# Splitting GpSimd's elementwise work into pieces, and a rounding between VectorE and ScalarE, in an attention tower

**Profiler page.** One profiled execution on the slowest core, in us unless ns is written; L12 is line 12 of the kernel. 1 busy time (PEld: TensorE's weight loads), 2 busy tenths in 40 slices (PEclk: granted clock), 3 DMA queues, 4 the chain that ended last, 5 costly groups with the idle time before them and its releaser, 6 DMA issues. The chain is left out here.

```text
span 6517.3 us, 113313 instructions
## 1 busy us (share of the span) xinstructions
PE 5798.6 (89%) x42813; PEld 2966.7 (46%) x42813; DVE 4050.2 (62%) x9254; ACT 3902.5 (60%) x5640; POOL 2154.2 (33%) x1862
## 2 busy tenths in 40 slices
PE   0289999999999999999999999999999999998698
PEld 0134444444444444444444444444444444444465
DVE  7566666666666666666666666666666666664344
ACT  0066666666666666666666666666666666666110
POOL 3313333333333333333333333333333333232200
PEclk9899999999999999999999999999999999999677
DMA  3532233333343322233343333223343333330111
GB/s 116 127 57 58 56 68 69 70 73 79 72 81 73 64 51 60 59 78 67 73 86 69 70 68 62 60 59 65 70 82 73 73 73 66 73 63 8 33 31 34
DMA packets 251871, 434.36 MB, mean 67 GB/s; under 512 B 80094, under 2 KB 125094, under 8 KB 251222
## 3 DMA queue, kind: packets, MB, share of 16 engines
q1 hardware_dynamic: 248277, 421.07, 31.6%
q0 software_dynamic: 3072, 6.30, 0.3%
HBM read 285.95 MB, written 139.02 MB: 65 GB/s over the span
## 5 line engine op out<-in xcount | busy, mean ns | idle before, releaser
L976 ACT ACTIVATE la_prob<-la_score 120x720 f32<-120x720 f32 x4608 | 3252.6, 771 | 1329.8 <-PE la_score L687 1319.6
L1099 DVE TENSOR_REDUCE la_neg_max<-la_job 120x1 f32<-120x360 f32 (+1 forms) x4608 | 2214.4, 524 | 1333.3 <-PE la_job L687 1331.1
L687 PE MATMUL la_out<-la_prob,la_v_aug 120*32 120x360 f32 (+1 forms) x18432 | 1677.2, 482 | 0.6 <-ACT la_prob L976 0.6
L687 PE MATMUL la_job<-la_k_stack,la_q_stack 48*120 48x360 f32 x4608 | 979.2, 386 | 76.9 <-DVE la_hid L1032 28.2
L687 PE MATMUL la_score<-la_q_stack,la_k_stack 50*120 50x360 f32 x4608 | 725.9, 365 | 191.2 <-ACT la_prob L976 190.9
L687 PEld LDWEIGHTS la_job<-la_k_stack,la_q_stack 48*120 48x120 f32 x4608 | 482.9, 180 | 825.1 <-issue 688.5
L687 PEld LDWEIGHTS la_out<-la_prob,la_v_aug 120*32 120x32 f32 (+1 forms) x18432 | 488.3, 110 | 672.7 <-issue 603.9
L687 PE MATMUL la_score<-la_c_stack,la_d_stack 48*120 48x360 f32 x4608 | 683.0, 358 | 81.3 <-ACT la_prob L976 71.0
L687 PEld LDWEIGHTS la_score<-la_q_stack,la_k_stack 50*120 50x120 f32 x4608 | 401.0, 181 | 435.6 <-ACT la_prob L976 371.0
L1287 POOL TENSOR_TENSOR la_part<-la_opT,la_part 96x1440 fp32r<-96x1440 f32 x96 | 312.4, 3255 | 827.8 <-DVE la_part L1041 827.8
L687 PEld LDWEIGHTS la_score<-la_c_stack,la_d_stack 48*120 48x120 f32 x4608 | 391.5, 180 | 319.2 <-issue 174.1
(11 more groups left out here) (171 smaller groups left out, 5583.8 us busy)
## 6 DMA issues: line engine op xcount, KB each, us to landing
parts_scratch<-la_part SPq DMA_DIRECT2D x192, 540.0 KB, 5.4
la_q_stack<-parts_scratch SPq DMA_DIRECT2D x576, 90.0 KB, 3.3
la_k_stack<-parts_scratch SPq DMA_DIRECT2D x576, 90.0 KB, 4.1
la_c_stack<-parts_scratch SPq DMA_DIRECT2D x576, 90.0 KB, 4.6
la_d_stack<-parts_scratch SPq DMA_DIRECT2D x576, 90.0 KB, 5.4
la_resid<-state_scratch SPq DMA_DIRECT2D x32, 540.0 KB, 9.2
state_scratch<-la_x SPq DMA_DIRECT2D x32, 540.0 KB, 10.1
la_c_tok<-state_scratch SPq DMA_DIRECT2D x64, 180.0 KB, 4.5
```

The lines of the kernel that those rows point to most:

```text
L687: return nc.tensor.matmul(out, a, b, start=start, stop=stop)
L976: nc.scalar.activation(prob[:, at % 3, 2 * pair:2 * pair + 2, :], score_ps[0:P, 2 * pair:2 * pair + 2, 0:HALF], ACT.Exp, scale=-1.0 if at ...
L1099: nc.vector.tensor_reduce(neg_max[:, g, half, col:col + 1], keys, AX.XY, ALU.max, negate=True).then_inc(bank_free[bank], 1)
```

**Timings so far.**

| what | value |
|---|---|
| time, median of 3 runs | 6511.42 us (6505.64 to 6539.93) |
| profiled execution, time | 6519.04 us |
| profiled execution, span | 6517.3 us |
| TensorE matmul busy | 5798.6 us (89%) |
| VectorE busy | 4050.2 us (62%) |
| ScalarE busy | 3902.5 us (60%) |
| GpSimd busy | 2154.2 us (33%) |
| TensorE's mean granted clock | 0.961 |

**Computes.**

```python
for i in range(L):                      # L = 4
    q, k, v, c = (heads(x @ W[i] + b[i]) for W, b in ...)
    cn = norm(c, axis=-1)
    s1 = 1.0 - c @ c.T / (cn * cn.T) + eye
    s2 = q @ k.T / sqrt(16)
    p  = 0.5 * softmax(s1) + 0.5 * softmax(s2)
    attn_out = layer_norm((p @ v) @ Wo[i] + bo[i] + x, g1[i], b1[i])
    h = gelu(attn_out @ Wi[i] + bi[i])
    x = layer_norm(h @ Wo2[i] + bo2[i] + attn_out, g2[i], b2[i])
```

**Modification.** GpSimd's instructions over all six tiles become three over two tiles each, and the subtraction of the low part becomes four over a quarter of the operand. The semaphores count pieces. The rounding of the high part is done by VectorE for the first half of the tokens and by ScalarE for the second.

```diff
+PIECES = [slice(t, t + 2) for t in range(0, T, 2)]
+LOW_PIECES = 2 * MT
...
+            def split_high(name, n, count):              # ScalarE
+
+                for m in range(MT):
+                    freed(act, name, n, 2 * m + 1)
+                if count > 1:
+                    act.wait_ge(parts_stored, 16 * PARTS * (count - 1))
+                nc.scalar.activation(part[0][:, :, HALF:S], opT_view[:, :, HALF:S], ACT.Identity).then_inc(high_ready, 1)
...
+                if at == Q_SPLIT_AT:
+                    split_high("q", n, 3 * n + 1)
+                if at == K_SPLIT_AT:
+                    split_high("k", n, 3 * n + 2)
+                if at == C_SPLIT_AT:
+                    split_high("c", n, 3 * n + 3)
...
             def split_high(name, n, count):              # VectorE
-                for i in range(4):
-                    freed(dve, name, n, i)
+                for m in range(MT):
+                    freed(dve, name, n, 2 * m)
                 if count > 1:
                     dve.wait_ge(parts_stored, 16 * PARTS * (count - 1))
-                nc.vector.tensor_copy(part[0][:, :, :], opT_view).then_inc(high_ready, 1)
+                nc.vector.tensor_copy(part[0][:, :, 0:HALF], opT_view[:, :, 0:HALF]).then_inc(high_ready, 1)
...
             def split_low(count):                        # GpSimd from here
-                gp.wait_ge(high_ready, count)
-                nc.gpsimd.tensor_tensor(part[1][:, :, :], opT_view, part[0][:, :, :].bitcast(F32),
-                                        ALU.subtract).then_inc(low_ready, 1)
+                gp.wait_ge(high_ready, 2 * count)
+                for m in range(MT):
+                    for half in range(2):
+                        cols = slice(half * HALF, (half + 1) * HALF)
+                        nc.gpsimd.tensor_tensor(part[1][:, m, cols], opT_view[:, m, cols], part[0][:, m, cols].bitcast(F32),
+                                                ALU.subtract).then_inc(low_ready, 1)
...
             def unit_c(n):
                 gp.wait_ge(summed, n + 1)
-                after(nc.gpsimd.tensor_tensor(c_norm[:], c_norm[:], minus_half[:], ALU.pow))
+                for rows in PIECES:
+                    cols = slice(rows.start * H, rows.stop * H)
+                    order.add(nc.gpsimd.tensor_tensor(c_norm[:, cols], c_norm[:, cols], minus_half[:, cols], ALU.pow))
+                gp.wait_ge(pool, order.now())
...
```

More of the change, by code:

```diff
@@ L579, in store_result @@
             def store_result(n):
-                sp.wait_ge(x_out, n + 1)
+                sp.wait_ge(x_out, len(PIECES) * (n + 1))
                 sp.dma_start(state_d[n].rearrange("(p t) d -> p t d", t=T), x1[:]).then_inc(x_stored, 16)
             def store_parts(operand, count):
-                sp.wait_ge(low_ready, count)
+                sp.wait_ge(low_ready, LOW_PIECES * count)
                 for i in range(PARTS):
@@ L869, in projection_jobs @@
                 if at == C_TURNED_AT:
-                    pe.wait_ge(c_unit, n + 1)
+                    pe.wait_ge(c_unit, len(PIECES) * (n + 1))
                     turn_operand(n, c_tok)
@@ L955, in projection @@
                     if QUERY_AT[at] == 0 and n:
-                        act.wait_ge(low_ready, 3 * n)
+                        act.wait_ge(low_ready, LOW_PIECES * (3 * n))
                     take_operand("q", n, QUERY_AT[at], bq_col)
@@ L959, in projection @@
                     if KEY_AT[at] == 0:
-                        act.wait_ge(low_ready, 3 * n + 1)
+                        act.wait_ge(low_ready, LOW_PIECES * (3 * n + 1))
                     take_operand("k", n, KEY_AT[at], bk_col)
+                if at == Q_SPLIT_AT:
[4 more added lines that the diff above has]
+                    split_high("c", n, 3 * n + 3)
             for at in range(STEP_TILES):
@@ L1009, in sum_squares @@
             def sum_squares(n):
-                dve.wait_ge(squared, n + 1)
+                dve.wait_ge(squared, len(PIECES) * (n + 1))
                 nc.vector.tensor_reduce(c_norm[:], squares_view.rearrange("p (h d) -> p h d", d=DH), AX.X,
@@ L1138, in tail @@
                     if PROJ_AT[at] == 0:
-                        dve.wait_ge(resid_in, n + 1)
+                        dve.wait_ge(resid_in, len(PIECES) * (n + 1))
                         if n:
@@ L1154, in tail @@
                     if t == 0:
-                        dve.wait_ge(resid_mid, n + 1)
+                        dve.wait_ge(resid_mid, len(PIECES) * (n + 1))
                     take_rows(slice(t, t + 1), full(dve, "mlp", n, t))
@@ L1164, in projection @@
                     if QUERY_AT[at] == 0 and n:
-                        dve.wait_ge(low_ready, 3 * n)
+                        dve.wait_ge(low_ready, LOW_PIECES * (3 * n))
                     take_operand("q", n, QUERY_AT[at], bq_col)
@@ L1170, in projection @@
                     if KEY_AT[at] == 0:
-                        dve.wait_ge(low_ready, 3 * n + 1)
+                        dve.wait_ge(low_ready, LOW_PIECES * (3 * n + 1))
                     take_operand("k", n, KEY_AT[at], bk_col)
@@ L1229, in input_residual @@
                 gp.wait_ge(mlp_loaded, 16 * N_MLP * (layer_of(n) + 1))
-                nc.gpsimd.tensor_tensor(resid[:], resid[:], bo[:, None, :].broadcast_to([P, T, D]),
-                                        ALU.add).then_inc(resid_in, 1)
+                for rows in PIECES:
+                    nc.gpsimd.tensor_tensor(resid[:, rows, :], resid[:, rows, :], bo[:, None, :].broadcast_to([P, 2, D]),
+                                            ALU.add).then_inc(resid_in, 1)
             def norm_rows(stats_ready, normed, n, rows_of):
@@ L1271, in middle_residual @@
                 gp.wait_ge(normed1, 2 * T * (n + 1))
-                gp.wait_ge(resid_in, n + 1)
+                gp.wait_ge(resid_in, len(PIECES) * (n + 1))
                 for half in range(2):
@@ L1279, in middle_residual @@
                 gp.wait_ge(pool, order.now())
-                after(nc.gpsimd.tensor_tensor(resid[:], resid[:], b1[:, None, :].broadcast_to([P, T, D]), ALU.add))
-                nc.gpsimd.tensor_tensor(resid[:], resid[:], bo2[:, None, :].broadcast_to([P, T, D]),
-                                        ALU.add).then_inc(resid_mid, 1)
-            def split_low(count):
-                gp.wait_ge(high_ready, count)
-                nc.gpsimd.tensor_tensor(part[1][:, :, :], opT_view, part[0][:, :, :].bitcast(F32),
-                                        ALU.subtract).then_inc(low_ready, 1)
+                for rows in PIECES:
+                    order.add(nc.gpsimd.tensor_tensor(resid[:, rows, :], resid[:, rows, :],
+                                                      b1[:, None, :].broadcast_to([P, 2, D]), ALU.add))
@@ new lines, in middle_residual @@
+                gp.wait_ge(pool, order.now())
+                for rows in PIECES:
+                    nc.gpsimd.tensor_tensor(resid[:, rows, :], resid[:, rows, :], bo2[:, None, :].broadcast_to([P, 2, D]),
+                                            ALU.add).then_inc(resid_mid, 1)
+            def split_low(count):
+                gp.wait_ge(high_ready, 2 * count)
[4 more added lines that the diff above has]
+                                                ALU.subtract).then_inc(low_ready, 1)
@@ L1290, in square_c @@
             def square_c(n):
-                gp.wait_ge(low_ready, 3 * n + 2)
+                gp.wait_ge(low_ready, LOW_PIECES * (3 * n + 2))
                 gp.wait_ge(c_taken, T * (n + 1))
-                c_flat = c_tok[:, :, :].rearrange("p t d -> p (t d)")
-                nc.gpsimd.tensor_tensor(squares_view, c_flat, c_flat, ALU.mult).then_inc(squared, 1)
+                for rows in PIECES:
+                    flat = c_tok[:, rows, :].rearrange("p t d -> p (t d)")
+                    nc.gpsimd.tensor_tensor(squares_view[:, rows.start * D:rows.stop * D], flat, flat, ALU.mult
+                                            ).then_inc(squared, 1)
@@ L1297, in unit_c @@
             def unit_c(n):
                 gp.wait_ge(summed, n + 1)
-                after(nc.gpsimd.tensor_tensor(c_norm[:], c_norm[:], minus_half[:], ALU.pow))
-                view = c_tok[:, :, :].rearrange("p t (h d) -> p (t h) d", d=DH)
-                nc.gpsimd.tensor_tensor(view, view, c_norm[:, :, None].broadcast_to([P, T * H, DH]),
-                                        ALU.mult).then_inc(c_unit, 1)
+                for rows in PIECES:
+                    cols = slice(rows.start * H, rows.stop * H)
+                    order.add(nc.gpsimd.tensor_tensor(c_norm[:, cols], c_norm[:, cols], minus_half[:, cols], ALU.pow))
@@ L1305, in result @@
+                gp.wait_ge(pool, order.now())
+                for rows in PIECES:
+                    view = c_tok[:, rows, :].rearrange("p t (h d) -> p (t h) d", d=DH)
+                    nc.gpsimd.tensor_tensor(view, view, c_norm[:, rows.start * H:rows.stop * H, None].broadcast_to([P, 2 * H, DH]),
```

(10 more changed lines are left out.)

**Forecast.** The prediction took TensorE to bound the kernel in the attention layers; 6511 us less 20 us of VectorE waits plus 10 us of ScalarE waits gave about 6501 us, predicted as 6502 us, range 6465 to 6550 us.

**Effect.** The edit saved 1.4% of the run time.

The changed kernel takes 6436.7 us (median of 4 runs, 6410.18 to 6441.39) against 6518.97 us (4 runs, 6505.64 to 6539.93). The ratio is 0.9863, with a 95% interval of 0.9823 to 0.9902. TensorE's busy time falls from 5798.6 to 5753.0 us with the same 42813 instructions, VectorE's falls from 4050.2 to 3941.6, ScalarE's rises from 3902.5 to 3962.5, and GpSimd's from 2154.2 to 2264.9.

What follows compares the result with a forecast made beforehand.

Steps and rivals of the forecast that it cites:

- TensorE bounds the layers, so only its waits can move the time: Attention layers: TensorE is busy 5798.6 of 6517.3 us, its work stays unchanged, so only its waits can change the time.
- GpSimd counts where it holds up VectorE: TensorE's waits for GpSimd's own results, at start and end, are a few tens of microseconds; GpSimd matters mainly through delaying VectorE.
- The cast's holder was named as the subtraction: VectorE's high rounding, median 907 ns, takes up to 3386 ns, read as interference from GpSimd's 3250 ns subtraction.
- Of the 71.5 us that TensorE waits for VectorE, 20 us can be saved: TensorE waits 28.2, 24.8 and 18.5 us for VectorE to empty its banks; 20 us of this was counted as saved.
- VectorE mostly waits for TensorE and so has room: VectorE mostly waits for TensorE, so little of its shortened work is on the path: 20 of 71.5 us.
- Sharing the rounding brings 38 us on VectorE, and costs 10 us of waits for ScalarE: Halving 96 roundings saves VectorE 0.4 us each; ScalarE gets 74 us more work, a tenth to a fifth becoming waits.
- the way to the other side: ScalarE's rounding delays each next exponential, TensorE waits for all 74 us: 6585 us; slower by over 0.5% had chance 0.23.
- GpSimd's extra instructions fall into its idle time: About 25 extra GpSimd instructions a step fit its idle time, costing less than 2 us, only at start and end.

**Why the time fell below the predicted range.**

The prediction was 6502 us, with 6465 to 6550 us as its range; 6436.7 us were measured. The main cause is that GpSimd's whole subtraction of k's low part, 3.25 us long, stretched VectorE's multiplication into la_ctx (0.35 us by itself) to as much as 2.93 us, in each step but the first and the last, and TensorE stood behind it and lost clock. With the subtraction alone in quarters the kernel took 6446.14 us, 61 us less than the 6507.45 us of the kernel before beside it; with k's subtraction alone made whole again, the changed kernel took 6461.86 us and lost over half of its gain (0.9936 instead of 0.9863 of the time before).

- **TensorE bounds the layers, so only its waits can move the time: half right.** Between the first and the last exponential its idle time fell by 41.1 us. Its busy time fell by another 55.9 us with the same 41342 instructions, mostly since the granted clock went from 0.98 to 0.99 (some 45 us, by an estimate from 174.4 and 84.5 us at the lower level). The clock was missing from the sum. In the kernel before, behind a wait of 1.41 us for VectorE, the clock was 0.51, and a group of matmuls took 2.51 instead of 1.42 us.
- **GpSimd counts where it holds up VectorE: right.** But the hold was read from the longest cast alone (3386 ns). The casts were held for 24.1 us in all, by the input residual; with this add alone in thirds the kernel took 6493.05 us, 21 us less than the kernel beside it. The larger hold, 70.5 us, was in the multiplication into la_ctx. It could be read before: 754 ns as a mean, against 366 ns for the same multiplication into la_partial.
- **The cast's holder was named as the subtraction: wrong.** The longest cast (3386 ns) resembles the subtraction (3250 ns), but in the timeline it is the input residual (2.65 us) that runs as the held casts start.
- **Of the 71.5 us that TensorE waits for VectorE, 20 us can be saved: mis-sized.** It measured 51.4 us: the wait for la_hid went from 28.2 us to none, that for la_neg_max from 24.8 to 1.6 us. Only the 18.5 us for la_maxT stayed (18.3). The step that failed is that VectorE mostly waits for TensorE and so has room. Over the whole span it does: 1331.1 us of its idle time ahead of the maxima (la_neg_max) end by TensorE. But behind a held operation it was the last to arrive.
- **Sharing the rounding brings 38 us on VectorE, and costs 10 us of waits for ScalarE: the cost was right, the gain was of no use beside the pieces.** ScalarE's rounding takes 0.81 us, and TensorE waits 8.4 us more for the exponentials, far from the 74 us of the way to the other side. With GpSimd's work in pieces and the rounding left whole on VectorE the kernel took 6427.05 us, 0.9882 of the time before, which can't be told from the whole change. With the rounding shared and GpSimd's work whole it took 6471.02 us, 36 us less than before: the multiplication came 1.28 us behind the start of the subtraction instead of 0.62 us and met less of it, and the cast was shorter. That is the same two waits by another way (la_hid 28.2 to 7.3 us, la_neg_max 24.8 to 7.1 us).
- **GpSimd's extra instructions fall into its idle time: wrong.** With squares, powers, the scaling of c, the other residual adds and the result in pieces, but the subtraction and the input residual whole and the rounding on VectorE, the kernel took 6567.08 us, 53 us more than before. The adds ahead of the subtraction became 0.55 us longer, so that it began just ahead of the multiplication and stretched it to 3.38 us. TensorE's idle time in the layers rose by only 2.0 us there; its busy time rose by 34.2 us, at the lower level of the clock for 248.2 instead of 174.4 us. In the full change the subtraction itself is in quarters, and the multiplication takes at most 1.18 us.

Open: part of the clock's gain. From the second step on, the trace's record of the clock has 39 falls to the lower level in the layers before and 14 after. Eleven of the 39 come at tile places 6 and 7, behind the cast; 22 come at places 46 and 62, where both kernels do the same. Those at 46 are found in every trace with the hold in la_ctx (4 to 15) and in those without it at most once. How a hold more than 20 places earlier acts so far on was not isolated. Nor was this: of the 14 falls that are left, 12 come at place 20, where the kernel before has 3.

**What to carry to other kernels.**

Compare the mean of an operation with that of its twin of the same shape, and its median with its longest: here an operation that took eight times its median was one that was held, and the timeline of the other engines at that moment named the holder. Where GpSimd and VectorE work on SBUF at once, ask which VectorE operation arrives behind which GpSimd instruction, and who waits behind that; cut that one instruction. Cutting the others makes GpSimd's work longer and can move the one that matters to a worse place (53 us slower here).

**What the runs showed of the hardware.**

- GpSimd's power did not hold VectorE, though it reads SBUF and takes 11.89 us. In the kernel before, in the timeline from 2021.78 to 2033.67 us:

```profile
2027.52 0.35 DVE L1073 TENSOR_TENSOR la_partial<-la_fixed,la_recip 120x192 f32<-120x192 f32 x1
2027.91 0.36 DVE L1077 TENSOR_TENSOR la_ctx<-la_ctx,la_partial 120x192 f32<-120x192 f32 x1
...
2021.78 11.89 POOL L1300 TENSOR_TENSOR la_c_norm<-la_c_norm,la_minus_half 120x72 f32<-120x72 f32 x1 [13.70 <-DVE la_c_norm L1012]
```

  In 31 of 31 such meetings la_partial took at most 349 ns. The rule of the Trainium skill, SBUF — State Buffer, section Who interferes with whom, would have it wait; the measurement decides, for this operation.
- Cutting costs GpSimd little but not nothing: four quarters of the subtraction took 3.81 us instead of 3.26, three thirds of an add 2.92 instead of 2.64 us.
- Idle stretches of TensorE of 1.41 and 1.58 us inside layers where it is busy for 94% of the time (5342.10 of 5702.7 us) were each followed by a stretch at the lower clock, which cost about 1.1 us more on one group of matmuls.
